# The value product of a small attention, turned round: values stationary in 32-column strips

### What is the reference?

```python
q = (x @ Wq + bq).reshape(b, s, H, HD)
k = (x @ Wk + bk).reshape(b, s, H, HD)
v = (x @ Wv + bv).reshape(b, s, H, HD)
scores = jnp.einsum('bqhd,bkhd->bhqk', q, k) / jnp.sqrt(jnp.float32(HD))
# softmax over k, then
# out = attn @ v, heads side by side, then out @ Wo + bo, added to x
```

### What does the change do?

The operands of the value product are swapped. The values of a pair of heads are now stationary, 32 columns wide: with zeros in place of the other head's 16 columns, so that two products, one for each head of the pair, add up to the pair's 32 rows of the result. Four pairs write to four strips of 32 PSUM partitions. The turned probabilities of a head are the moving operand (108 columns). The sums are made in the same way, with ones in place of the values, so that each lies on the same partition and column layout as the result. The result thus comes as feature by token, the form that `project` wants; `turn_o` and the copy by ScalarE are gone. VectorE inverts 128x108 sums in place of 108x8. The value bias is taken through the output weights once, ahead of the pipeline, and added to the output bias.

```diff
@@ buffers
-    v17 = pair("v17", [G, HEADS, HD + 1])
+    vz = pair("vz", [G, HEADS // 2, 4, HD])
+    oz = sb("oz", [G, 2, PAIR])
+    bvb = sb("bvb", [P, G])
+    bo2 = sb("bo2", [G, P])
...
-    rs = pair("rs_", [G, HEADS])
-    on = pair("on_", [G, HEADS, HD])
+    rs = pair("rs_", [P, G])
...
-        "MM": [("x2", 2, "x2_copied"), ("highway2", 1, "gate2_done"), ("pv", 5, "on_done"), ("y", 2, "h3_done"),
-               ("o", 5, "oT_copied_")],
+        "MM": [("x2", 2, "x2_copied"), ("highway2", 1, "gate2_done"), ("pv", 5, "oT_made"), ("y", 2, "h3_done")],
...
@@ gpsimd
-            nc.gpsimd.tensor_tensor(xb[t.par][:, :], x4[t.par][:, :], row("bo", G), ALU.add).then_inc(s["xb_done"], 1)
+            if isinstance(t.n, int) and t.n == 0:
+                pool.wait_ge(s["bo_made"], 1)
+            nc.gpsimd.tensor_tensor(xb[t.par][:, :], x4[t.par][:, :], bo2[:, :], ALU.add).then_inc(s["xb_done"], 1)
...
@@ tensor
+        pe.wait_ge(s["bv_spread"], 1)
+        nc.tensor.matmul(S[0:G, 0, 0:P], bvb[:, :], V("Wo"), start=True, stop=True).then_inc(s["bo_moved"], 1)
...
-        def turn_o(t):
-            done(pe, "on_done", t)
-            bank_read(pe, "o", t)
-            nc.tensor.transpose(AT["o"][:, 0:G], on[t.par][:, :, :].rearrange("p h d -> p (h d)"), Wident[0:G, 0:G])\
-              .then_inc(s["oT_done_"], 1)
...
-            for h in range(HEADS):
-                b, at = h // HALF, h % HALF * FOUR
-                mm = nc.tensor.matmul(T[0:G, b, at:at + FOUR], pT[t.par][:, h, :],
-                                      v17[t.par][:, b * HALF:(b + 1) * HALF, :].rearrange("p h d -> p (h d)"),
-                                      start=True, stop=True)
+            for r in range(2):
+                for q in range(HALF):
+                    nc.tensor.matmul(T[q * PAIR:(q + 1) * PAIR, 0, 0:G],
+                                     vz[t.par][:, q, 2 * r:2 * r + 2, :].rearrange("p k d -> p (k d)"),
+                                     pT[t.par][:, 2 * q + r, :], start=(r == 0), stop=(r == 1))
+            for r in range(2):
+                for q in range(HALF):
+                    mm = nc.tensor.matmul(T[q * PAIR:(q + 1) * PAIR, 0, G:2 * G], oz[:, r, :], pT[t.par][:, 2 * q + r, :],
+                                          start=(r == 0), stop=(r == 1))
             mm.then_inc(s["pv_done_"], 1)
...
-            (project("out", oT, "Wo", "oT_copied_", "wo_done"), 6), (turn_gp, 2), (scores, 4),
+            (project("out", oT, "Wo", "oT_made", "wo_done"), 6), (turn_gp, 2), (scores, 4),
...
@@ scalar
-            nc.scalar.activation(v17[t.par][:, :, 0:HD], AT["v"][0:G, 0:P].rearrange("p (h d) -> p h d", h=HEADS),
-                                 ACT.Identity).then_inc(s["v_copied"], 1)
+            nc.scalar.activation(vz[t.par][:, :, 0:4:3, :],
+                                 AT["v"][0:G, 0:P].rearrange("p (q r d) -> p q r d", q=HALF, r=2), ACT.Identity).then_inc(s["v_copied"], 1)
...
-            (values, 4), (copy(oT, AT["o"][:, 0:G], "oT_done_", "wo_done", "oT_copied_", bias=col("bv1")), 5),
+            (values, 4),
...
@@ vector
+        nc.vector.tensor_copy(bvb[:, :], col("bv1").broadcast_to([P, G])).then_inc(s["bv_spread"], 1)
+        nc.vector.memset(oz[:, :, :], 0.0).then_inc(s["ones_spread"], 1)
+        dve.wait_ge(s["ones_spread"], 1)
+        for r in range(2):
+            nc.vector.memset(oz[:, r, r * HD:(r + 1) * HD], 1.0).then_inc(s["consts"], 1)
...
+        dve.wait_ge(s["bo_moved"], 1)
+        nc.vector.tensor_tensor(bo2[:, :], S[0:G, 0, 0:P], row("bo", G), ALU.add).then_inc(s["bo_made"], 1)
...
-            nc.vector.reciprocal(rs[t.par][:, :].rearrange("p (b h) -> p b h", b=2), o[:, :, :, HD])\
-              .then_inc(s["rs_done"], 1)
+            nc.vector.reciprocal(rs[t.par][:, :], T[:, 0, G:2 * G]).then_inc(s["rs_done"], 1)
...
-            nc.vector.tensor_tensor(on[t.par][:, :, :].rearrange("p (b h) d -> p b h d", b=2), o[:, :, :, 0:HD],
-                                    over(rs[t.par][:, :].rearrange("p (b h) -> p b h", b=2), 3, HD, [G, 2, HALF, HD]),
-                                    ALU.mult).then_inc(s["on_done"], 1)
+            nc.vector.tensor_tensor(oT[t.par][:, :], T[:, 0, 0:G], rs[t.par][:, :], ALU.mult).then_inc(s["oT_made"], 1)
```

More of the change, by code:

```diff
@@ L680, in block1 @@
     ROWS = HALF * HD
-    FOUR = HALF * (HD + 1)
+    PAIR = 2 * HD
     member = sb("member", [P, G], BF16)
@@ L729, in block1 @@
              "rstd4_done mv5_done ve5_done rstd5_done x4_done xb_done x4T_done x4T_copied q_done_ q_copied k_done k_copied "
-             "kb_done v_done v_copied s_done less_done ex_done pT_done_ pT_copied_ pv_done_ rs_done on_done "
-             "oT_done_ oT_copied_ wo_done y5_done nb_done nT_done tT_copied logits_done logits_kept").split()
+             "kb_done v_done v_copied s_done less_done ex_done pT_done_ pT_copied_ pv_done_ rs_done bv_spread ones_spread bo_moved bo_made "
+             "oT_made wo_done y5_done nb_done nT_done tT_copied logits_done logits_kept").split()
     s = {n: sem(n) for n in names}
@@ L797, in _ @@
         nc.gpsimd.memset(eps[:, :], EPS).then_inc(s["consts"], 1)
-        nc.gpsimd.memset(v17[0][:, :, :], 1.0).then_inc(s["consts"], 1)
-        nc.gpsimd.memset(v17[1][:, :, :], 1.0).then_inc(s["consts"], 1)
+        nc.gpsimd.memset(vz[0][:, :, :, :], 0.0).then_inc(s["consts"], 1)
+        nc.gpsimd.memset(vz[1][:, :, :, :], 0.0).then_inc(s["consts"], 1)
         pool.wait_ge(s["consts"], 5)
@@ L842, in _ @@
         pe.wait_ge(weights1_in, 16 * (W1_PARTS + 2))
-        pe.wait_ge(s["consts"], 7)
+        pe.wait_ge(s["consts"], 9)
+        pe.wait_ge(s["bv_spread"], 1)
+        nc.tensor.matmul(S[0:G, 0, 0:P], bvb[:, :], V("Wo"), start=True, stop=True).then_inc(s["bo_moved"], 1)
         def highway(k, xin, x_name):
@@ L965, in _ @@
             (turn("y", yT, "yT_done", "y_done", P), 2), (project_turned("q", "Wq", "q_done_"), 3),
-            (project("v", x4T, "Wv", "x4T_copied", "v_done"), 4), (turn_o, 5), (turn_probs, 4)],
+            (project("v", x4T, "Wv", "x4T_copied", "v_done"), 4), (turn_probs, 4)],
             GROUPS, *LOOP)
@@ L970, in _ @@
         act.wait_ge(s["halves"], 6)
-        act.wait_ge(s["consts"], 7)
+        act.wait_ge(s["consts"], 9)
         def exponentials(t):
@@ L1058, in _ @@
         nc.vector.tensor_scalar(bq_scaled[:, :], col("bq1"), SCALE, None, ALU.mult).then_inc(s["halves"], 1)
-        dve.wait_ge(s["consts"], 7)
+        nc.vector.tensor_copy(bvb[:, :], col("bv1").broadcast_to([P, G])).then_inc(s["bv_spread"], 1)
[3 more added lines that the diff above has]
+            nc.vector.memset(oz[:, r, r * HD:(r + 1) * HD], 1.0).then_inc(s["consts"], 1)
+        dve.wait_ge(s["consts"], 9)
+        dve.wait_ge(s["bo_moved"], 1)
+        nc.vector.tensor_tensor(bo2[:, :], S[0:G, 0, 0:P], row("bo", G), ALU.add).then_inc(s["bo_made"], 1)
         def moments(k, src, stats, mv):
@@ L1122, in keep_logits @@
               .then_inc(s["logits_kept"], 1)
-        o = T[0:G, :, 0:HALF * (FOUR + HD + 1)].rearrange("p b (h d) -> p b h d", h=HALF)
         def reciprocals(t):
             done(dve, "pv_done_", t)
-            nc.vector.reciprocal(rs[t.par][:, :].rearrange("p (b h) -> p b h", b=2), o[:, :, :, HD])\
-              .then_inc(s["rs_done"], 1)
+            nc.vector.reciprocal(rs[t.par][:, :], T[:, 0, G:2 * G]).then_inc(s["rs_done"], 1)
         def divide(t):
             done(dve, "rs_done", t)
-            reused(dve, "oT_done_", t)
-            nc.vector.tensor_tensor(on[t.par][:, :, :].rearrange("p (b h) d -> p b h d", b=2), o[:, :, :, 0:HD],
-                                    over(rs[t.par][:, :].rearrange("p (b h) -> p b h", b=2), 3, HD, [G, 2, HALF, HD]),
-                                    ALU.mult).then_inc(s["on_done"], 1)
+            reused(dve, "wo_done", t)
+            nc.vector.tensor_tensor(oT[t.par][:, :], T[:, 0, 0:G], rs[t.par][:, :], ALU.mult).then_inc(s["oT_made"], 1)
         def third_residual(t):
```

### Where does the old version spend its time?

The page is one execution under the profiler, slowest core; times in us unless marked ns, Lnnn a source line. Parts: engine busy times, 40 slices in busy tenths (PEclk is TensorE's granted clock), DMA queues, the critical chain, the costliest instruction groups (busy, mean ns, idle before and its releaser), DMA issues. The chain is left out here.

```text
span 502.5 us, 12093 instructions
## 1 busy us (share of the span) xinstructions
PE 395.9 (79%) x2998; PEld 316.9 (63%) x2999; DVE 282.0 (56%) x1008; ACT 305.4 (61%) x1016; POOL 193.8 (39%) x378
## 2 busy tenths in 40 slices
PE   4779899999751588999999999999988320099992
PEld 4546566766530466878788787787867210099992
DVE  2345566666563445687877877878664340035551
ACT  1456677767740244789888888888876100067771
POOL 1414533333212232345454454444432037524443
PEclk9979999999965555899999999999998555589998
DMA  5667665655421980000000000000000012223331
GB/s 179 182 178 199 182 187 185 173 168 146 137 75 31 361 358 5 6 10 16 10 20 9 9 18 9 14 13 9 18 11 23 9 33 86 81 66 99 94 93 35
DMA packets 45777, 44.45 MB, mean 88 GB/s; under 512 B 22904, under 2 KB 39116, under 8 KB 45424
## 3 DMA queue, kind: packets, MB, share of 16 engines
q1 hardware_dynamic: 40448, 31.33, 21.3%
q10 hardware_dynamic: 2592, 7.08, 4.3%
q0 software_dynamic: 2704, 5.65, 3.7%
HBM read 27.05 MB, written 17.90 MB: 89 GB/s over the span
## 5 line engine op out<-in xcount | busy, mean ns | idle before, releaser
L483 ACT ACTIVATE ex<-s,less 128x64 f32<-128x64 f32 x144 | 36.3, 336 | 18.7 <-DVE less L647 18.7
L977 ACT ACTIVATE ex<-bank,less 108x108 f32<-108x108 f32 x176 | 44.4, 359 | 0.4 <-DVE less L1186 0.4
L809 POOL TENSOR_TENSOR rstd<-ve,pow_col 108x1 f32<-108x1 f32 x66 | 39.1, 592 | 5.2
L806 POOL TENSOR_TENSOR ve<-mv,eps_ 108x1 f32<-108x1 f32 x66 | 13.0, 197 | 68.9 <-DVE mv L1067 68.9
L912 PE MATMUL bank<-v,pT 108*108 108x68 f32 x352 | 38.8, 265 | 0.4 <-ACT pT L1002 0.4
L1282 POOL DMA_INDIRECT out<-res,to x25 | 24.0, 959 | 36.4 <-DVE res L1459 25.5
L912 PEld LDWEIGHTS bank<-v,pT 108*108 108x108 f32 x352 | 36.5, 180 | 1.2 <-ACT pT L1002 0.7
L377 PE MATMUL bank<-w,patch 128*128 128x128 f32 x216 | 30.1, 292 | 8.5 <-DMA patch<-patches 5.9
L1370 ACT ACTIVATE hT<-bank,first_w 128x128 f32<-128x128 f32 x100 | 28.5, 368 | 13.3 <-PE bank L1331 7.4
L1363 ACT ACTIVATE t2T<-bank,cols 128x128 f32<-128x128 f32 x25 | 11.6, 469 | 38.9 <-PE bank L1324 38.7
L1324 PE MATMUL bank<-w,nt 128*128 128x128 f32 x25 | 7.3, 295 | 34.9 <-DMA nt<-sorted_dram 34.9
(11 more groups left out here) (204 smaller groups left out, 1201.7 us busy)
## 6 DMA issues: line engine op xcount, KB each, us to landing
bd_dram<-bd SPq DMA_DIRECT2D x18, 508.0 KB, 3.1
patch<-patches ACTq DMA_DIRECT2D x18, 384.0 KB, 3.7
bs<-bd_dram SPq DMA_DIRECT2D x36, 128.0 KB, 3.1
sorted_dram<-empty SPq DMA_DIRECT2D x1, 3225.0 KB, 16.0
W_sb<-W SPq DMA_DIRECT2D x1, 2064.0 KB, 18.2
W_sb<-W SPq DMA_DIRECT2D x1, 2048.0 KB, 21.7
rest<-sorted_dram SPq DMA_DIRECT2D x25, 65.0 KB
nt<-sorted_dram SPq DMA_DIRECT2D x25, 64.0 KB
```

The costliest lines, as they stand in the source:

```text
L483: e = nc.scalar.activation(ex[t.par][:, h * IMAGES:(h + 1) * IMAGES], s1[t.par][:, h, :], ACT.Exp, bias=less[t.par][:, h:h + 1])
L809: nc.gpsimd.tensor_tensor(rstd[t.par][:, :], ve[t.par][:, :], pow_col[0:G, :], ALU.pow)\
L977: e = nc.scalar.activation(ex[t.par][:, h, :], S[0:G, h // HALF, (h % HALF) * G:(h % HALF + 1) * G], ACT.Exp, bias=less[t.par][:, h:h + 1])
```

### How long did it take before?

| | before |
|---|---|
| time, median of 3 runs | 503.01 us (502.74 to 504.13) |
| profiled execution: its time, its span | 504.26 us, 502.5 us |
| TensorE (PE) busy over the span | 395.9 us, 79% |
| ScalarE (ACT) busy | 305.4 us, 61% |
| VectorE (DVE) busy | 282.0 us, 56% |
| 260 to 300 us: PE, ACT, DVE busy | 38.88, 33.99, 31.56 of 40 us |
| 260 to 300 us: granted TensorE clock | 1.00 |
| `attend`, all records: first and last start | 208.5 us, 390.8 us |

### What did the forecast say?

The prediction took the second stage's step to be bound by a ring of TensorE and ScalarE. It counted 2 us over 20 steps and about 1.5 us at the end: 503.0 - 3.5 = 499.5 us, range 489 to 507.

### What happened to the run time?

Slower: a run takes 3.9% more time than it did.

The changed kernel takes 522.14 us (median of 10 runs, 518.03 to 525.3) against 502.88 us before (10 runs): a ratio of 1.0387, 95% interval 1.0349 to 1.0426. It is slower by 19.3 us.

What follows compares the result with a forecast made beforehand.

Steps and rivals of the forecast that it cites:

- The reciprocal grows from 8 to 108 elements a row: Second stage, VectorE: inverting the wider sums was to take about 0.3 us in place of 0.20, priced like the gate scores' 0.33.
- delays the gate scores by 0.1: Second stage, VectorE: the longer reciprocal was to make the gate scores 0.1 us later in each step.
- a ring of TensorE and ScalarE: Second-stage step: TensorE waits for ScalarE's exponentials before turning the probabilities; ScalarE then waits 0.54 us for the highway product.
- the pause behind VectorE's gate scores: Second-stage step before the change: TensorE already pauses 0.25 us before the query product, until the gate scores end.
- The strips run abreast: Value products: 32 records in four column strips at once, about 0.9 to 1.2 us, 0.5 to 0.8 less than before.
- strips in file: Rival: the four column strips run one after another, 3.7 us, kernel at about 538 us; slower had chance 0.20 overall.
- Most of the gain became waiting: Second-stage step: most of the 0.5 to 0.8 us saved on value products was to become waiting for ScalarE's exponentials.
- 0.1 was counted: Second stage: a gain of 0.1 us a step for 20 steps, 2 us in all.
- TensorE's own work did not set the pace: Judges the rival that TensorE alone sets the pace: 0.8 us x 20 steps, 487 us; no chance of its own given.
- 1.5 had been counted: End of the second stage: about 1.5 us gained as the last groups' chain loses a turn, a copy and some products.

### Why was the prediction wrong?

Forecast were 499.5 us, range 489 to 507; the kernel took 522.14. The main cause is VectorE's reciprocal: on the new layout each sum stands 16 times over (108 elements to a row in place of 8), and the operation takes 0.82 us in place of 0.20. With this operation alone replaced by a copy of the same shape (0.26 us) the changed kernel took 498.38 us.

**The step that failed: "The reciprocal grows from 8 to 108 elements a row, from 0.20 to about 0.3 us", and delays the gate scores by 0.1.** Its price was taken from another operation of that width, the gate scores' 0.33 us, as if a reciprocal passed elements at the rate of a multiplication. It takes 6.2 ns an element (164 ns for 1 and 294 ns for 22 in the trace before); simple two-input operations take about 1.1 ns (156 ns for 8, 291 ns for 128), so about 0.83 us was there to be read. The Trainium skill, VectorE: DVE Perf Modes, First, the fixed hardware budget, says that the reciprocal is an iterated division with a repeat count of 8; the trace agrees in kind, with about 5.5 times the time per element of simple operations. The gate scores started 1.05 us after the reciprocal began, 0.58 before: a delay of 0.47 us, not 0.1.

**Where the operation stood.** The prediction took the step for a ring of TensorE and ScalarE, with the value products beside ScalarE's gates and exponentials. It named the pause behind VectorE's gate scores and a delay of 0.1 us for them, but did not follow VectorE's side of the ring on: y, reciprocal, multiplication, gate scores, and only then TensorE's turn of y, its query and value products and the turn of the probabilities. That chain had no room for 0.6 us more: in the kernel before it already brought the turn of the probabilities 0.21 us after the exponentials. In the changed kernel TensorE's pause at the turn of y grew to 0.8 to 1.1 us, and the turn of the probabilities came 0.46 us after the exponentials had ended. With useless filler products in that pause, which held the clock at 1.00 there, the changed kernel took 513.72 us; this longer chain cost 7.8 us in 17 steps over the kernel with the copy.

**What the sum lacked: the clock.** No term allowed for TensorE slowing down. It had a granted clock of 1.00 from 208 to 368 us before and 0.92 after; following a pause of 0.83 us the clock fell to 0.50 for some 3 us, and eight transposes took 1.60 us in place of 0.91. They were this slow in eight of the 16 steps of that stretch. The clock cost 10.9 us in 17 steps by the traces, and 6.7 us by the times of all runs: the difference to the kernel with the filler, which took nothing away but the pause and brought the clock back to 1.00. The long reciprocal added by itself to the kernel before, whose products were unchanged, took it from 501.73 us to 516.46 to 528.75 in four runs: shorter products are not needed for the loss.

**What held.** The strips run abreast: 32 records in 0.95 us, where 0.9 to 1.2 was forecast and 3.7 in file (32 at 0.116 us). The Trainium skill, TensorEngine Tiling (Array Packing), Theoretical Speedup, gives up to four times where a dimension is 32 or less; the trace agrees, with 3.7 / 0.95 = 3.9 times by that estimate. So the strongest way to slower that was named, strips in file, was not what happened. Most of the gain became waiting, as forecast: with the copy in place of the reciprocal 17 steps took 153.5 us against 153.9 before, 0.02 us a step where 0.1 was counted, while the products were 0.76 us shorter. So TensorE's own work did not set the pace, though its busy share was 97% before. From the eighteenth group's products to the end the kernel with the copy was 3.7 us faster in the traces (136.4 against 140.1 us), where 1.5 had been counted (about 3.4 of it lies ahead of the third stage, whose choice of experts may differ without the division). At 498.38 us it is near the forecast of 499.5, but that is luck: by the traces the gain a step was counted too high and that at the end too low, and the two errors cancel.

### What carries over to other kernels?

Price an operation that gets wider by rows of the same operation at two widths, not by another operation of that width. When a layout repeats a value so that it lies beside the data it scales, ask what a slow elementwise operation then costs: the 8 sums of a token became 128, and the arithmetic on them grew with them. And where engines form a ring, work taken from one may come back as a pause, and a pause on TensorE can cost more than its length: here the work that followed ran at half the clock in half of the steps.

### What did the runs show of the hardware that was not expected?

- VectorE's float32 reciprocal took 826 ns for 108 elements to a row and 202 for 8 (sums in PSUM), 294 for 22 and 164 for 1 (in SBUF); a copy of the 108 from PSUM took 263 ns.
- With a pause of 0.8 to 1.1 us a step, between stretches in which TensorE was nearly full, eight transposes behind the pause took about 1.6 us in eight of 16 steps, and in one of these steps the clock stood at 0.50 for some 3 us (0.92 on average from 208 to 368 us). With pauses of 0.06 to 0.52 us at the same place it stayed at 1.00.
- Six records of useless products, 0.81 us a step, brought the kernel from a ratio of 1.0387 to 1.0253.
- How far the clock falls differs between executions of one kernel: with the long reciprocal in the old kernel, runs of 516.46 and 528.75 us had mean clocks of 0.878 and 0.842.
